# Expert weights asked for in four parts, feed-forward weights at later steps, one value projection moved to the start

## The chip, the cores and the metric

The kernel runs on all eight cores of one Trainium2 chip (two dies: cores 0 to 3 and cores 4 to 7). There is one launch. Each core computes the first layer for all 32 sequences, with its own four sequences first, and hands out the result of its own four only; the cores don't talk to each other. The metric is the device time of the slowest core in microseconds (us).

## The reference, cut to what matters

`x` is 32 sequences of 128 tokens with 128 features, `ctx_1024` a context of the same shape. Four residual blocks follow each other:

```python
x = x + L0_xattn(layernorm(x), ctx)   # cross attention, 16 heads of 8, biases on q, k, v and out
x = x + L0_ffn(layernorm(x))          # fake-quantised feed-forward: one scale from max|x| over ALL of x
x = x + L1_xattn(layernorm(x), ctx)   # cross attention with a causal mask
x = x + L1_ffn(layernorm(x))          # mixture of 16 experts (4 per token) and one shared expert
```

The scale of the quantised feed-forward block is a maximum over the whole batch. That is why each core runs the first attention block over all 32 sequences, and this is the longest part of the program. The experts' weights `w1`, `w3`, `w2` (16 matrices of 128x128 each, and a shared matrix `sw1`, `sw3`, `sw2`) are used only in the last block.

## The kernel before, in words

**Chunks and steps.** In `layer(0)` the 32 sequences are taken in 8 chunks of 4. The work is a software pipeline written out by hand over steps s = -12 to 37. At step s TensorE makes the scores of sequence s (`scores`, L548, two halves), the transposed scores of sequence s - 3 (`scores_T`, L567, four groups), the product with the values of sequence s - 4 (`product_v`, L594) and the later products of older sequences. VectorE takes the maxima of the scores (`maxima`, L871, two a step), ScalarE the exponentials (`probs`, L745, four a step).

**Pieces.** Each chunk c has four projections: keys (K), the turned normalised x (XT), queries (Q) and values (V). The table `PIECES` gives the step at which each is issued; its order is also the order in which ScalarE keeps them and counts them in `kept`. `piece` (L502 to L526) makes a piece on TensorE in a bank of PSUM, `keep_piece` copies it out on ScalarE, and `make_low` on VectorE makes a low half for K and Q. The pieces of chunk 0 have banks of their own (0, 1, 6, 5); every later piece uses bank 5, so that each must wait until the one before it is kept, and its low half made.

**The row of maxima.** The negated maxima of sequence b become one row of the queries' operand `QDW`: `turn_maxima` (L579), a copy by ScalarE (L751) and `store_maxima` (L758), a DMA of 4 KB that ScalarE issues at step b + 1. `scores_T(b, 0)` at step b + 3 waits for it.

**Queues.** SP issues, in the order of the steps, the loads of `x` and of the context (`load_ctx`, L326), the stores of keys and queries to scratch memory and their loads back (`KPB`, `QDW`), and one feed-forward weight per step (L394). GpSimd (POOL) normalises chunks, adds biases, and brings the experts' weights: `load_weights` asks for one kind (w1, w3 or w2) with two DMAs into `w_raw` (16 experts, 1024 KB, L463; the shared one, 64 KB, L464), and `split_weights` later splits it in two halves of columns into a high and a low part (L454, L456). In POOL's program the loads are at steps 6, 14 and 22 and the splits at 10, 14, 18, 22, 26 and 30. POOL is paced by `spread_done` (L850 on VectorE) at steps 6, 10, 14 and so on; between two of these it runs straight through.

**The start.** Before step 0 TensorE makes chunk 0's pieces and the biases (`turn_biases`, L629, L630). ScalarE copies the biases out as `BO` (L814) and this counts `biases_made`. After the first scores TensorE waits for it, since the fill matmuls that follow (`warm`, L1044) write the same bank 7.

Of the kernel before, what the change touches and what calls it, by code (L numbers as in the profile page):

```python
# [78 lines left out]
def build(nc, x, ctxT, w, consts, outT):  # L79
    ds = bass.ds  # L80
    with ExitStack() as top:
# [123 lines left out]
        def layer(L):  # L205
# [9 lines left out]
            if first:  # L215

                PIECES = [(p - 9, 0, p) for p in range(4)]
                PIECES += [(step, 1, p) for step, p in enumerate((K_PIECE, XT_PIECE, Q_PIECE, V_PIECE))]
                PIECES += [(4 * c + p - 5, c, p) for c in range(2, chunks) for p in range(4)]
                PIECES += [(4 * chunks + p - 5, chunks, p) for p in (K_PIECE, V_PIECE)]  # L220
            else:
                PIECES = []
# [14 lines left out]

            X_BY_ACT, X_BY_SP = (-9, -7), (2, 6, 10, 14)

            def load_x(eng, n):  # L240
# [10 lines left out]
            def piece_bank(c, p):  # L251

                return bank[(0, 1, 6, 5)[p]] if first and c == 0 else bank[5]

# [6 lines left out]
            with ExitStack() as own:  # L261
# [11 lines left out]
                if first:  # L273
                    CX = osb("CX", [P, 2, CT])
                    NWT = osb("NWT", [P, 2, 2, CB])
                    w_raw = osb("w_raw", [P, n_w])
                    w_in, w_split = sem("expert_weights_loaded"), sem("expert_weights_split")
                    cx_in = [sem(f"ctx_loaded{u}") for u in range(2)]
                    st0, agg0, xn1, pstep = sem("stats_in"), sem("moments_in"), sem("x_out_normed"), sem("norm_step")
                    spread, last_root = sem("k_spread"), sem("last_root")  # L280
                    act_spread = sem("k_spread_by_act")
                    stored_k = [sem(f"k_stored{u}") for u in range(2)]
# [35 lines left out]
                with nc.Block() as block:  # L318
                    @block.sync
                    def _(sp):  # L320
                        def load_ctx(c):
                            if c >= 2:

                                sp.wait_ge(piece_mm, order[c - 2, V_PIECE] + 1)
                            col = c % NC
                            sp.dma_start(CX[:, c % 2, :], ctxT[:, col * CT:(col + 1) * CT]).then_inc(cx_in[c % 2], 16)  # L326
# [47 lines left out]
                        for s in range(START, LAST):  # L374
                            for c in range(chunks + first):
                                if first and c >= 2 and s == 4 * c - 7:
                                    load_ctx(c)
# [12 lines left out]
                            if first and s in X_BY_SP:  # L390
                                load_x(sp, 2 + len(X_BY_ACT) + X_BY_SP.index(s))
                            if first and 0 <= s - 8 < len(ffn_loads):
                                dst, src = ffn_loads[s - 8]
                                sp.dma_start(dst, src).then_inc(ffn_in, 16)  # L394
# [7 lines left out]
                    def _(pool):  # L402
# [45 lines left out]
                        def split_weights(n, half):  # L448

                            a, b = (("w1", "sw1"), ("w3", "sw3"), ("w2", "sw2"))[n]  # L450
                            hi, lo = (part[:, n * n_w:(n + 1) * n_w] for part in (w_hi, w_lo))
                            cols = slice(half * n_w // 2, (half + 1) * n_w // 2)
                            pool.wait_ge(w_in, 32 * (n + 1))
                            nc.gpsimd.tensor_copy(hi[:, cols], w_raw[:, cols]).then_inc(w_split, 1)  # L454
                            pool.wait_ge(w_split, 4 * n + 2 * half + 1)
                            nc.gpsimd.tensor_tensor(lo[:, cols], w_raw[:, cols], hi[:, cols], ALU.subtract).then_inc(w_split, 1)  # L456

                        def load_weights(n):
                            a, b = (("w1", "sw1"), ("w3", "sw3"), ("w2", "sw2"))[n]
                            if n:  # L460
                                pool.wait_ge(w_split, 4 * n)
                            raw = w_raw[:, :].rearrange("p (e i) -> p e i", i=D)
                            pool.dma_start(raw[:, 0:E, :], w[a]).then_inc(w_in, 16)  # L463
                            pool.dma_start(raw[:, E, :], w[b]).then_inc(w_in, 16)  # L464

                        if first:
                            prepare_pool(pool, root)
                            for s in range(START, LAST + 3):
# [18 lines left out]
                                for n in range(3):  # L487
                                    for half in range(2):
                                        if s == 8 * n + 4 * half + 10:
                                            split_weights(n, half)  # L490
                                    if s == 6 + 8 * n:
                                        load_weights(n)
                            own_power(pool, last_root)
# [6 lines left out]
                    def _(pe):  # L500
                        def piece(c, p):
                            n = order[c, p]  # L502
                            u = q_slot(c)
                            out = piece_bank(c, p)
                            if not first or n >= 4:

# [8 lines left out]
                            if p == K_PIECE:  # L515
                                pe.wait_ge(cx_in[u], 16 * (c // 2 + 1))
                                ins = nc.tensor.matmul(out[:, :], WK[:, weights, :], CX[:, u, :], start=True, stop=True)  # L517
                            if p == V_PIECE:
                                for j in range(CB):
                                    ins = nc.tensor.matmul(out[:, j * D:(j + 1) * D], CX[:, u, j * S:(j + 1) * S],  # L520
                                                           WV[:, weights, :], start=True, stop=True)
# [48 lines left out]
                        def turn_maxima(b):  # L570
# [4 lines left out]
                            if first and b == 0:  # L575
                                pe.wait_ge(kept, order[0, XT_PIECE] + 1)
                            if first and b == 0:
# [1229 lines left out]
```

## Time and profile before

| | us |
|---|---|
| three runs | 305.21, 305.27, 308.71 (median 305.27) |
| profiled execution | 306.22 |
| span of its slowest core (core 1) | 304.4 |
| spans of all cores | 298.4 to 304.4 |
| PE / DVE / ACT / POOL busy on core 1 | 268.6 / 235.4 / 191.9 / 147.1 |

The span runs from the first to the last instruction of a core; the profiled execution is 1.82 us longer than its slowest span. The first layer ends at about 176 us of core 1's span, the quantised feed-forward block takes until about 226 us, the second attention until about 257 us, and the experts the rest. The page reports the slowest core; the trace can be asked about each of the eight. In the rows below a number in square brackets is the idle time of the engine ahead of an instruction, with what ended it; `xN` counts instructions of a merged row.

### The profile page before, as it was taken

What the parts mean: (1) busy time and instruction counts of PE and PEld (TensorE: products, weight loads), DVE (VectorE), ACT (ScalarE), POOL (GpSimd) and SP (SyncE); (2) the same over time, 40 slices, a digit from 0 to 9 for tenths busy, and PEclk for the clock granted to TensorE, in tenths of its full rate; (3) what the DMA queues carried; (4) which work ended last, traced back from release to release, by engine and by line L of the source; (5) the groups of instructions that cost most, each with busy time, mean ns of one, the idle gap of its engine ahead of it and who ended that gap; (6) DMA issues with size and microseconds to landing.
All of it is one profiled execution on the core that took longest, in us unless ns stands there. A gap on an engine that the chain in (4) does not pass through costs nothing. (4 is left out here: it accounts for less than half of the span.)

```text
span 304.4 us, 6969 instructions; the slowest of 8 cores (298.4 to 304.4 us)
## 1 busy us (share of the span) xinstructions
PE 268.6 (88%) x2420; PEld 164.8 (54%) x2420; DVE 235.4 (77%) x567; ACT 191.9 (63%) x401; POOL 147.1 (48%) x203
## 2 busy tenths in 40 slices
PE   8998999799999899998998829765589799999995
PEld 8763566466666576664655615321473257644442
DVE  3796699679999989999798964799757514697763
ACT  6436787668878777786777436998102574447553
POOL 8187507028589694878482211565321000205771
PEclk9999899989999999999999975999599999999999
DMA  7676516946363843428310000000002000000000
GB/s 165 183 201 174 124 29 151 268 122 184 86 180 102 224 136 107 124 57 250 106 55 3 1 3 0 1 0 0 2 0 82 24 3 2 1 2 0 0 3 34
DMA packets 25525, 24.27 MB, mean 80 GB/s; under 512 B 4001, under 2 KB 23650, under 8 KB 25106
## 3 DMA queue, kind: packets, MB, share of 16 engines
q1 hardware_dynamic: 21072, 18.91, 22.7%
q0 software_dynamic: 528, 3.34, 4.0%
q10 hardware_dynamic: 3890, 1.57, 2.1%
q8 instruction: 20, 0.33, 0.5%
q14 instruction: 15, 0.12, 0.1%
HBM read 16.33 MB, written 7.34 MB: 78 GB/s over the span
## 5 line engine op out<-in xcount | busy, mean ns | idle before, releaser
L871 DVE TENSOR_REDUCE M<-PS 128x8 bf16<-128x1024 f32 x72 | 87.2, 1215 | 10.2 <-PE PS L548 9.4
L745 ACT ACTIVATE PT<-PS 128x512 f32<-128x512 f32 x144 | 82.7, 600 | 15.7 <-PE PS L567 14.2
L567 PE MATMUL PS<-QDW,KPB 97*128 97x512 f16 x144 | 55.2, 393 | 4.6 <-DMA QDW<-MT 4.5
L594 PE MATMUL PS<-PT,VR 128*25 128x128 f32 x1152 | 39.8, 278 | 0.0
L1044 PE MATMUL PS<-onesf 128*128 128x128 f32 x204 | 33.2, 314 | 2.3 <-DVE onesf L1032 1.1
L1044 PEld LDWEIGHTS PS<-onesf 128*128 128x128 f32 x204 | 29.4, 222 | 4.9 <-issue 3.1
L594 PEld LDWEIGHTS PS<-PT,VR 128*25 128x25 f32 x1152 | 30.1, 105 | 2.5 <-issue 1.7
L548 PE MATMUL PS<-KD,HL 32*128 32x512 f16 x144 | 28.6, 389 | 1.3 <-DVE M L871 1.3
L417 POOL TENSOR_TENSOR NWT<-MV,CONST 128x4 f32<-128x4 f32 x14 | 2.8, 197 | 53.0 <-DVE KD L850 34.5
L567 PEld LDWEIGHTS PS<-QDW,KPB 97*128 97x128 f16 x144 | 13.5, 97 | 24.5 <-issue 21.0
L1502 POOL TENSOR_TENSOR HLE<-HE,HH 128x512 f16<-128x512 f32 x15 | 17.3, 1158 | 19.2 <-ACT HH L1618 19.1
L764 ACT COPY OT<-PS 128x256 f32<-128x256 f32 x36 | 13.4, 373 | 16.6 <-PE PS L594 16.6
L859 DVE RECIPROCAL REC<-PS 128x16 f32<-128x16 f32 x36 | 9.1, 253 | 16.5 <-PE PS L606 16.0
L606 PEld LDWEIGHTS PS<-packed,OT 128*128 128x128 f32 x144 | 19.1, 191 | 3.7 <-ACT OT L764 1.3
L606 PE MATMUL PS<-packed,OT 128*128 128x72 f32 x144 | 20.7, 265 | 0.4 <-ACT OT L764 0.4
L721 ACT ACTIVATE HL<-PS,packed 128x512 f16<-128x512 f32 x17 | 11.7, 687 | 12.4 <-PE PS L517 8.8
L1419 ACT ACTIVATE SL<-PS,SWX 128x512 f32<-128x512 f32 (+1 forms) x24 | 16.5, 746 | 0.3 <-PE PS L1371 0.2
L1371 PE MATMUL PS<-XQ,WGT 128*128 128x512 bf16 (+1 forms) x24 | 10.3, 428 | 6.8 <-ACT SL L1419 3.6
L154 POOL TENSOR_TENSOR RSTD<-VAR,CONST 128x3 f32<-128x3 f32 (+1 forms) x2 | 1.4, 708 | 29.7 <-DVE VAR L149 28.7
L548 PEld LDWEIGHTS PS<-KD,HL 32*128 32x128 f16 x144 | 6.9, 91 | 16.0 <-issue 7.9
L621 PE MATMUL PS<-packed,OF 128*128 128x128 f32 x72 | 14.8, 287 | 0.4 <-ACT OF L769 0.4
L418 POOL TENSOR_TENSOR NWT<-NWT,CONST 128x4 f32<-128x4 f32 x14 | 14.3, 1022 | 1.1
(225 smaller groups left out, 591.2 us busy)
## 6 DMA issues: line engine op xcount, KB each, us to landing
k_scratch<-HL SPq DMA_DIRECT2D x27, 128.0 KB, 2.7
q_scratch<-HL SPq DMA_DIRECT2D x27, 128.0 KB, 3.4
KPB<-k_scratch SPq DMA_DIRECT2D x9, 384.0 KB
QDW<-q_scratch SPq DMA_DIRECT2D x36, 96.0 KB
w_raw<-in_w POOLq DMA_DIRECT2D x3, 1024.0 KB, 6.5
CX<-in_ctxT SPq DMA_DIRECT2D x9, 256.0 KB, 4.4
X<-in_x SPq DMA_DIRECT2D x6, 256.0 KB, 4.4
QDW<-MT ACTq DMA_DIRECT2D x36, 4.0 KB, 2.6
```

What stands on the lines that cost most here:

```text
L418: link(nc.gpsimd.tensor_tensor(r, v, CONST[:, 1, :], ALU.pow))
L548: ins = nc.tensor.matmul(bank[at + k], HL[rows, u, q_hi, tok], KD[rows, u, :, tok], start=first, stop=True, tile_position=(rows.start, 0))
L567: nc.tensor.matmul(bank[2 + g % 2], KP[u][0:MROW + 1, g, tok], QD[u][0:MROW + 1, g, :, tok], start=first, stop=True).then_inc(st_mm, 1)
L594: ins = nc.tensor.matmul(bank[4][32 * c:32 * c + VS, half * S:(half + 1) * S], values[:, start:start + VS], PT[:, b % 2, n // HG, n % HG * ...
L606: ins = nc.tensor.matmul(bank[6][:, half * NP * VW:(half + 1) * NP * VW], OT[:, b % 2, half * S:(half + 1) * S], used_rows, start=True, st ...
L621: nc.tensor.matmul(bank[7][:, S:S + D], OF[:, b % 2, :], WO[:, L, :], start=True, stop=True).then_inc(proj, 1)
L745: nc.scalar.activation(PT[:, b % 2, g, :], bank[2 + g % 2], ACT.Exp, scale=SCALE).then_inc(exped, 1)
L764: nc.scalar.copy(OT[:, b % 2, :], bank[4][:, 0:2 * S]).then_inc(ot_kept, 1)
L871: nc.vector.tensor_reduce(M[:, b % 2, 2 * HG * half:2 * HG * (half + 1)], PS[:, at:at + 1024].rearrange("p (h t) -> p h t", t=S), AX.X, AL ...
L1044: nc.tensor.matmul(at, onesf[:, :], onesf[:, :], start=True, stop=True)
L1419: nc.scalar.activation(SL[0:rows, m % RING, :], bank[m % 2][0:rows, :], ACT.Silu, scale=SWX[0:rows, i:i + 1]).then_inc(silu, 1)
L1502: return engine.tensor_tensor(HL[:, j % SLOTS, :], hidden(j), HH[:, j % SLOTS, :], ALU.subtract)
```

## The change

Four edits, all of them in `layer(0)`:

1. The experts' weights of a kind are asked for in four DMAs (5, 4, 4 and 3 experts, the shared one behind the last) at steps 8n + 3, 8n + 5, 8n + 7 and 8n + 9. Each half of `w_raw` has a semaphore, the halves are cut after expert 9, and a part waits only for the split of its own half.
2. The eight feed-forward weight loads on SP move from steps 8 to 15 to steps 17, 18, 20, 21, 22, 24, 25 and 26.
3. The value piece of chunk 1 moves from step 3 to step -5, into bank 6 (the bank of chunk 0's turned x).
4. The context of chunk 2 is loaded at step -3 where it was step 1, and a context load waits for both pieces that read the slot.

```diff
-                PIECES += [(step, 1, p) for step, p in enumerate((K_PIECE, XT_PIECE, Q_PIECE, V_PIECE))]
+                PIECES += [(-5, 1, V_PIECE)]
+                PIECES += [(step, 1, p) for step, p in enumerate((K_PIECE, XT_PIECE, Q_PIECE))]
...
+            FFN_LOAD_STEPS = (17, 18, 20, 21, 22, 24, 25, 26)
...
+                if first and (c, p) == (1, V_PIECE):
+                    return bank[6]
...
+                    W_PARTS = [slice(0, 5), slice(5, 9), slice(9, 13), slice(13, E)]
+                    W_HALVES = [slice(0, 9 * D), slice(9 * D, n_w)]
...
-                                sp.wait_ge(piece_mm, order[c - 2, V_PIECE] + 1)
+                                sp.wait_ge(piece_mm, max(order[c - 2, K_PIECE], order[c - 2, V_PIECE]) + 1)
...
-                                if first and c >= 2 and s == 4 * c - 7:
+                                if first and c >= 2 and s == (-3 if c == 2 else 4 * c - 7):
...
-                            cols = slice(half * n_w // 2, (half + 1) * n_w // 2)
-                            pool.wait_ge(w_in, 32 * (n + 1))
+                            cols = W_HALVES[half]
+                            pool.wait_ge(w_in[half], (32, 48)[half] * (n + 1))
...
-                                pool.wait_ge(w_split, 4 * n)
+                                pool.wait_ge(w_split, 4 * (n - 1) + 2 * half + 2)
...
-                            pool.dma_start(raw[:, 0:E, :], w[a]).then_inc(w_in, 16)
-                            pool.dma_start(raw[:, E, :], w[b]).then_inc(w_in, 16)
+                            pool.dma_start(raw[:, experts, :], w[a][:, experts, :]).then_inc(w_in[half], 16)
+                            if part == len(W_PARTS) - 1:
+                                pool.dma_start(raw[:, E, :], w[b]).then_inc(w_in[half], 16)
...
-                                    if s == 6 + 8 * n:
-                                        load_weights(n)
+                                    for part in range(len(W_PARTS)):
+                                        if s == 8 * n + 2 * part + 3:
+                                            load_weights(n, part)
...
-                            if not first or n >= 4:
+                            if not first or n > 4:
...
-                                pe.wait_ge(kept, order[0, XT_PIECE] + 1)
+                                pe.wait_ge(kept, order[1, V_PIECE] + 1)
```

**TensorE, from the biases to the first scores, and at step 3.** L548 and L559 are the scores, L567 and L578 the transposed scores, L520 and L531 a value piece, L517 and L526 a key piece, L1044 and L1055 fill matmuls, L579 and L590 the turned maxima (the lines move down by 7 to 11 in the changed file). Before:

```order
L630 MATMUL PS<-bor,onesf 128x128
L548 MATMUL PS<-KD,HL 128x512 x2
L1044 MATMUL PS<-onesf 128x128 x3
...
L579 MATMUL PS<-packedb,M 16x128
L548 MATMUL PS<-KD,HL 128x512 x2
L567 MATMUL PS<-QDW,KPB 128x512
L520 MATMUL PS<-packed,CX 128x128 x4
L517 MATMUL PS<-CX,packed 128x512
L567 MATMUL PS<-QDW,KPB 128x512
```

After:

```order
L641 MATMUL PS<-bor,onesf 128x128
L531 MATMUL PS<-packed,CX 128x128 x4
L559 MATMUL PS<-KD,HL 128x512 x2
L1055 MATMUL PS<-onesf 128x128 x3
...
L590 MATMUL PS<-packedb,M 16x128
L559 MATMUL PS<-KD,HL 128x512 x2
L578 MATMUL PS<-QDW,KPB 128x512
L526 MATMUL PS<-CX,packed 128x512
L578 MATMUL PS<-QDW,KPB 128x512
```

The value piece now stands between the biases and the first scores, and at step 3 the key piece of chunk 2 follows the transposed scores directly.

**ScalarE, at the same place.** L721 and L732 keep the queries of chunk 0, L729 and L740 keep values, L814 and L825 keep the biases, L816 and L827 belong to the feed-forward scale. Before, then after:

```order
L721 ACTIVATE HL<-PS,packed 128x512
L814 COPY BO<-PS 128x256
L816 ACTIVATE SIG<-clips 128x2
```

```order
L732 ACTIVATE HL<-PS,packed 128x512
L740 COPY VR<-PS 128x64x8
L825 COPY BO<-PS 128x256
L827 ACTIVATE SIG<-clips 128x2
```

The copy of the values stands ahead of the copy of the biases.

**POOL, steps 2 to 6.** L445 and L451 add biases to a chunk of x, L417 to L425 (L423 to L431) normalise a chunk, L463, L464 (L470, L472) are the weights' DMAs. Before, then after:

```order
L445 TENSOR_TENSOR X<-X,BO 128x512
L417 TENSOR_TENSOR NWT<-MV,CONST 128x4
...
L425 TENSOR_TENSOR XN<-XN,NWT 128x512
L445 TENSOR_TENSOR X<-X,BO 128x512
L463 DMA w_raw<-in_w 128x2048
L464 DMA w_raw<-in_sw 128x128
```

```order
L451 TENSOR_TENSOR X<-X,BO 128x512
L470 DMA w_raw<-in_w 128x640
L470 DMA w_raw<-in_w 128x512
L423 TENSOR_TENSOR NWT<-MV,CONST 128x4
...
L431 TENSOR_TENSOR XN<-XN,NWT 128x512
L451 TENSOR_TENSOR X<-X,BO 128x512
L470 DMA w_raw<-in_w 128x512
L470 DMA w_raw<-in_w 128x384
L472 DMA w_raw<-in_sw 128x128
```

The four parts stand in two pairs: two parts behind one another ahead of the normalisation of step 6, and two parts with the shared expert where the whole load was.

## Rows read from the trace of the kernel before

**Rows 1.** Spans and mean granted clock of three cores.

```profile
core 1: 304.4 us, clock 0.961
...
core 3: 299.0 us, clock 0.959
...
core 6: 304.1 us, clock 0.955
```

**Rows 2.** Timeline of PE, core 1: start, us, instruction, idle before and its end.

```profile
59.84 0.51 PE L567 MATMUL PS<-QDW,KPB 97*128 97x512 f16 x1 [2.23 <-DMA QDW<-MT]
...
106.66 0.38 PE L567 MATMUL PS<-QDW,KPB 97*128 97x512 f16 x1 [0.81 <-DMA QDW<-MT]
...
143.31 0.38 PE L567 MATMUL PS<-QDW,KPB 97*128 97x512 f16 x1 [1.48 <-DMA QDW<-MT]
```

**Rows 3.** Timeline of DVE, core 1: first maxima of steps 10, 11, 14, 15.

```profile
57.83 1.21 DVE L871 TENSOR_REDUCE M<-PS 128x8 bf16<-128x1024 f32 x1
...
66.44 1.21 DVE L871 TENSOR_REDUCE M<-PS 128x8 bf16<-128x1024 f32 x1
...
79.48 1.21 DVE L871 TENSOR_REDUCE M<-PS 128x8 bf16<-128x1024 f32 x1
...
84.08 1.21 DVE L871 TENSOR_REDUCE M<-PS 128x8 bf16<-128x1024 f32 x1
```

**Rows 4.** One window, core 1: length, busy times, granted clock, DMA share, GB/s.

```profile
60.00:61.00 1.00, 1.00 (x4) 0.43 (x3) 0.11 (x1) 0.60 (x1) 0.00 (x0) 0.50 0.95 296
```

**Rows 5.** DMA issues in windows at 51.74, 81.57, 99.21 us: KB, us to landing.

```profile
QDW<-MT ACTq DMA_DIRECT2D x1, 4.0 KB, 7.9
...
QDW<-MT ACTq DMA_DIRECT2D x1, 4.0 KB, 2.3
...
QDW<-MT ACTq DMA_DIRECT2D x1, 4.0 KB, 7.3
```

**Rows 6.** Timeline of POOL, core 1, steps 2 to 6.

```profile
33.65 1.27 POOL L445 TENSOR_TENSOR X<-X,BO 128x512 f32<-128x512 f32 x1
44.83 0.20 POOL L417 TENSOR_TENSOR NWT<-MV,CONST 128x4 f32<-128x4 f32 x1 [9.91 <-DVE KD L850]
...
50.94 0.77 POOL L463 DMA_DIRECT2D w_raw<-in_w  x1
```

**Rows 7.** Timeline of PE, core 1: first value piece, first fill, step 3.

```profile
8.56 1.05 PE L520 MATMUL PS<-packed,CX 128*128 128x128 f32 x8
...
15.07 0.94 PE L1044 MATMUL PS<-onesf 128*128 128x128 f32 x6 [0.24 <-ACT BO L814]
...
27.14 1.13 PE L520 MATMUL PS<-packed,CX 128*128 128x128 f32 x8
28.98 1.86 PE L517 MATMUL PS<-CX,packed 128*128 128x512 f32 x2 [0.71 <-ACT VR L729]
```

**Rows 8.** Timeline of ACT, core 1: first values kept, biases kept.

```profile
9.65 0.63 ACT L729 COPY VR<-PS 128x512 f32<-128x512 f32 x1 [0.20 <-PE PS L520]
...
14.65 0.37 ACT L814 COPY BO<-PS 128x256 f32<-128x256 f32 x1 [0.78 <-PE PS L630]
```

**Rows 9.** Timeline of DVE, core 4: first maxima of steps 3 and 5.

```profile
25.10 1.22 DVE L871 TENSOR_REDUCE M<-PS 128x8 bf16<-128x1024 f32 x1 [0.74 <-PE PS L548]
...
35.46 1.21 DVE L871 TENSOR_REDUCE M<-PS 128x8 bf16<-128x1024 f32 x1
```

**Rows 10.** Timeline of DVE, core 6: first maxima of steps 3, 5, 10, 11.

```profile
25.95 1.23 DVE L871 TENSOR_REDUCE M<-PS 128x8 bf16<-128x1024 f32 x1 [0.74 <-PE PS L548]
...
38.72 1.22 DVE L871 TENSOR_REDUCE M<-PS 128x8 bf16<-128x1024 f32 x1
...
60.06 1.21 DVE L871 TENSOR_REDUCE M<-PS 128x8 bf16<-128x1024 f32 x1
...
68.41 1.21 DVE L871 TENSOR_REDUCE M<-PS 128x8 bf16<-128x1024 f32 x1
```

**Rows 11.** Timeline of PE, core 3: the only wait for the row.

```profile
57.78 0.38 PE L567 MATMUL PS<-QDW,KPB 97*128 97x512 f16 x1 [1.00 <-DMA QDW<-MT]
```

More of the change, by code:

```diff
@@ L276, in layer @@
                     w_raw = osb("w_raw", [P, n_w])
-                    w_in, w_split = sem("expert_weights_loaded"), sem("expert_weights_split")
+                    w_in, w_split = [sem(f"expert_weights_loaded{half}") for half in range(2)], sem("expert_weights_split")
+                    W_PARTS = [slice(0, 5), slice(5, 9), slice(9, 13), slice(13, E)]
+                    W_HALVES = [slice(0, 9 * D), slice(9 * D, n_w)]
                     cx_in = [sem(f"ctx_loaded{u}") for u in range(2)]
@@ L391, in _ @@
                                 load_x(sp, 2 + len(X_BY_ACT) + X_BY_SP.index(s))
-                            if first and 0 <= s - 8 < len(ffn_loads):
-                                dst, src = ffn_loads[s - 8]
+                            if first and s in FFN_LOAD_STEPS:
+                                dst, src = ffn_loads[FFN_LOAD_STEPS.index(s)]
                                 sp.dma_start(dst, src).then_inc(ffn_in, 16)
@@ L456, in split_weights, with load_weights @@
                             nc.gpsimd.tensor_tensor(lo[:, cols], w_raw[:, cols], hi[:, cols], ALU.subtract).then_inc(w_split, 1)
-                        def load_weights(n):
+                        def load_weights(n, part):
                             a, b = (("w1", "sw1"), ("w3", "sw3"), ("w2", "sw2"))[n]
+                            half, experts = part // 2, W_PARTS[part]
                             if n:
-                                pool.wait_ge(w_split, 4 * n)
+                                pool.wait_ge(w_split, 4 * (n - 1) + 2 * half + 2)
                             raw = w_raw[:, :].rearrange("p (e i) -> p e i", i=D)
-                            pool.dma_start(raw[:, 0:E, :], w[a]).then_inc(w_in, 16)
-                            pool.dma_start(raw[:, E, :], w[b]).then_inc(w_in, 16)
+                            pool.dma_start(raw[:, experts, :], w[a][:, experts, :]).then_inc(w_in[half], 16)
+                            if part == len(W_PARTS) - 1:
+                                pool.dma_start(raw[:, E, :], w[b]).then_inc(w_in[half], 16)
                         if first:
@@ L518, in piece @@
                             if p == V_PIECE:
+                                if first and c == 1:
+                                    pe.wait_ge(cx_in[u], 16)
                                 for j in range(CB):
```

## The prediction

> **What bounds the kernel now.** I read four views, in this order. First the list of cores: the metric is the slowest core, and the slowest, core 1, has 304.4 us, core 6 nearly as much, core 3 only 299.0 [rows 1]. Something costs some cores 5 us that it does not cost others, although all run the same program. Second, the timeline of TensorE on core 1 in the first layer, for its gaps. TensorE and VectorE fill each other's time there, and the large gaps have one cause: the transposed scores wait three times for the row of maxima, a DMA of 4 KB, for 2.23, 0.81 and 1.48 us [rows 2]. Third, the first maxima of each step on VectorE, which show what such a gap costs in the end. Step 10 took 66.44 - 57.83 = 8.61 us, while step 14, at the same place in its chunk, took 84.08 - 79.48 = 4.60 [rows 3]. So the gap of 2.23 us cost 4.01 us, because after it the granted clock was 0.50 of 2.4 GHz, the lower of its two levels (1.2 GHz) [rows 4]. The two shorter gaps brought no such fall and I count them as they stand. Core 1 loses 4.01 + 0.81 + 1.48 = 6.30 us to this row.
>
> Fourth, the DMA view, asked for the moment of a single row. The row issued at 51.8 us took 7.9 us to land, the one at 99.2 took 7.3, and one at the place of the second in another chunk took 2.3 [rows 5]. The first came less than 1 us behind POOL's request for 1024 KB of experts' weights at 50.94 [rows 6]; the other two slow rows have the same neighbour. I read from this how long a row may take: 7.9 - 2.23 = 5.67 us at step 10, and 7.3 - 0.81 = 6.49 at step 20. A row that lands sooner costs nothing.
>
> **The change part by part.**
>
> *The weights in four parts.* The steps 3 and 5 do not pace POOL, which runs on from the biases that end at 33.65 + 1.27 us and then idles 9.91 us until 44.83 [rows 6]. So the parts go out in pairs: 576 KB at about 35 us, then 512 KB at 50.94, where 1088 KB stood, and so on: six bursts of about half the size for three. A whole burst added 7.3 - 2.3 = 5.0 to 7.9 - 2.3 = 5.6 us to a row's landing [rows 5]. If the addition goes with the bytes, 576 of 1088 KB add 5.6 x 0.53 = 3.0, and the row lands after 5.3 us. That is 0.4 us inside the tightest allowance, 5.67. So I take all three stalls as gone and no new one, 6.30 us on core 1. The bounds are 0 (rows as late as before) and 6.30. The nine further issues cost POOL about 9 x 0.77 us [rows 6], in its idle stretches like the one of 9.91; if that cover were gone, a chunk would be normalised 1 to 2 us later, and its turning is several steps behind.
>
> *The feed-forward weights.* In time they stood behind the first burst; now they fall to steps 17 to 26. They free the DMA engines at step 10, which the half burst above does not count. Their reader is VectorE at step 31; the last is issued at step 26, some 5 x 4.6 = 23 us ahead [rows 3], and a load of any kind in the rows lands within 8. At nothing. Behind them on SP stand stores and loads of keys and queries, for which TensorE never waited (its DMA waits are those of rows 2 and nothing else). The earlier context load is behind the queries' store and ahead of the keys' load on SP: at nothing for the same reason.
>
> *The value piece at step -5.* At the start it costs. Ahead of the fill matmuls at 15.07 [rows 7] came the copy of the biases at 14.65 [rows 8]. Now TensorE makes the value piece first, 1.05 us [rows 7], then ScalarE copies it, 0.63, and then the biases, 0.37 [rows 8]. With the biases' products ending near 14.4 the fill starts at 14.4 + 1.05 + 0.63 + 0.37 = 16.45: 1.4 us later, and the first three steps with it, since TensorE and VectorE both are full there. At step 3 it saves: from the start of the value piece at 27.14 to the key piece that had to wait for its copy at 28.98 are 1.84 us [rows 7]. Net gain 1.84 - 1.4 = 0.44. Bounds: 1.84 gained if slack in the start swallows the delay; 1.4 lost if the key piece then waits just as long for VectorE's low half.
>
> *The clock at step 3.* On core 1 the key piece after that wait ran 1.86 us [rows 7], on its way to the lower clock. Core 6 needed 38.72 - 25.95 = 12.77 us for steps 3 and 4 [rows 10], core 4 only 35.46 - 25.10 = 10.36 [rows 9]: 2.41 us lost on core 6. The gap of 0.71 us for the value copy goes; the wait of 0.7 us for the maxima just before stays. I take the clock as kept, so 2.41 on core 6; bounds 0 and 2.41.
>
> **The sum**, on the profiled execution, core by core, since the slowest decides:
>
> - core 1: 304.4 - 6.30 - 0.44 = 297.7 (less if its clock at step 3 is kept too)
> - core 6: its step 10 took 68.41 - 60.06 = 8.35, so 3.75 too much [rows 10]: 304.1 - 3.75 - 2.41 - 0.44 = 297.5
> - core 3: it waited once, 1.00 [rows 11]: 299.0 - 1.00 - 0.44 = 297.6
>
> They meet at 297.6, and the remaining cores, slow before for the same stalls, should come in below. With the 1.82 us around the span that is 299.4, against 306.22. The median of the runs stood 0.95 below the profiled execution, which would make 298.5. Part of that 0.95 was the stalls' own chance, so I say 299.0.
>
> **The rivals.**
>
> *The allowance is just missed.* 0.4 us is little. If two of the half bursts still make a row late, at step 7 or 10, by as much as core 3's 1.00 us [rows 11] or somewhat more, with the clock kept, 2 to 3 us come back: about 301.5. For it: the addition of 5.6 us is one core's, and others waited longer at step 10. Against it: the second part of a pair is requested 0.7 us after the first, partly behind the row. Chance 0.20.
>
> *The row is late for another reason than the bytes ahead of it.* Its few packets would share the engines by turns with those of the weights, so that the size of the burst would not matter and only the traffic as a whole (keys, queries, context) would. Then the stalls stay and core 1 keeps 304.4 - 0.44 = 304.0; with 1.82 - 0.95 that is 304.9. By the Trainium skill, "DMA: Bandwidth & Descriptors", section "Queues, rings and completion order", each DMA engine goes round the queues that have work, packet by packet. Taken alone that gives this rival, 304.9. Against it stand the rows: at like places in the chunk a row took 2.3 us without a burst and 7.3 to 7.9 behind one [rows 5]. Chance 0.10.
>
> *The start loses more than step 3 gives back.* The key piece still waits for VectorE, the 1.4 us stay, and a core still falls to the lower clock: core 6 at 304.1 - 3.75 + 1.4 = 301.8, 302.6 as a time. Against it: the low half it waits for was made before 27.14, when the value piece began with the same wait. Chance 0.05.
>
> *Slower: each half burst holds a row as long as a whole one.* If the delay belongs to a request and not to its bytes, six bursts stall where three did: twice 6.30 on core 1, and 1.4 us at the start, 304.4 + 6.30 + 1.4 = 312.1, or 313 as a time. It decides from the point at which half-burst rows land later than 5.67 us at four or more of the six places. Against it: in between, with nothing but other requests on the queues, rows of 2.3 us are seen [rows 5]. Chance 0.03.
>
> That the parts don't do what the words say, going out in pairs and not singly, is in the forecast.
>
> **How the numbers follow.** The forecast has 0.62, the rivals 0.20, 0.10, 0.05 and 0.03. The forecast's own range goes from 298.5 - 1.4 = 297.1 (the start's delay swallowed) to 300.3 (0.9 us of the clock or of a stall left). The range to hold 8 in 10 takes in the just-missed allowance and the lost start, up to 302.6; it leaves out the second and the last rival. A measurement of this kernel can tell about 2% from no change, so faster means under 0.98 x 305.27 = 299.2. That cuts the forecast in two: I put 0.7 of it below, 0.43, and 0.03 of the just-missed case. Faster 0.46, within 2% 0.51, slower 0.03.
>
> **What would show it.** On the slowest core's TensorE no wait for the row of maxima over 0.3 us at steps 7, 10, 16, 20, 24 and 28, and rows behind a pair of parts landing in 4 to 5.7 us. Steps of 4.2 to 4.6 us throughout from step 8. The first fill at about 16.4 us, and the first maxima of step 3 1.2 to 1.4 later than before, those of step 5 0.4 earlier than core 4's. Spans of all cores within 2 us of each other. Wrong if the waits remain, if steps 3 and 4 still take over 10.4 us together, or if a wait of VectorE or TensorE for POOL appears.

## The result, and the profile after

The changed kernel takes 303.77 us (median of 20 runs, 300.38 to 315.12), the kernel before 305.96 (median of 20, 305.21 to 309.71). The ratio is 0.989, with an interval of 0.986 to 0.9919: about 1% faster, where 299.0 us (some 2%) was predicted, and above the top of the predicted range, 302.6. Two of the 20 runs (307.03 and 315.12) count as slow, and the ratio leaves such runs out.

Half of the forecast is to be seen at once. The group of the transposed scores, on the page of the changed kernel (line, engine, operation, tiles, count | busy, mean ns | idle time ahead and what ended most of it), has lost its waits for the row of maxima:

```profile
L578 PE MATMUL PS<-QDW,KPB 97*128 97x512 f16 x144 | 54.8, 389 | 0.3 <-ACT PT L756 0.2
```

This is core 1, which before waited 2.23, 0.81 and 1.48 us there [rows 2]. But the slowest core still has 302.1 us, and the cores did not come together. The list of cores of the changed kernel (span, mean granted clock), to set beside [rows 1]:

```profile
core 1: 302.1 us, clock 0.955
core 2: 297.1 us, clock 0.971
core 3: 300.5 us, clock 0.966
core 4: 297.4 us, clock 0.971
...
core 7: 300.5 us, clock 0.966
```

Five cores have 297.1 to 298.5, which is the forecast; cores 1, 3 and 7 have 2 to 4 us more. In the other runs that the ratio compares it is the same picture with other cores: the fastest core has 295.5 to 297.6 us, the slowest 298.6 to 302.9.

**Where core 1 loses it.** The first maxima of steps 0, 1, 3 and 5 on VectorE (start, duration, instruction), which answer to [rows 9] and [rows 10], first on core 1 and then on core 4:

```profile
16.96 1.23 DVE L882 TENSOR_REDUCE M<-PS 128x8 bf16<-128x1024 f32 x1 [0.60 <-PE PS L559]
...
23.62 1.23 DVE L882 TENSOR_REDUCE M<-PS 128x8 bf16<-128x1024 f32 x1 [2.51 <-PE PS L559]
...
30.39 1.23 DVE L882 TENSOR_REDUCE M<-PS 128x8 bf16<-128x1024 f32 x1 [0.74 <-PE PS L559]
...
38.85 1.22 DVE L882 TENSOR_REDUCE M<-PS 128x8 bf16<-128x1024 f32 x1
```

```profile
16.41 1.22 DVE L882 TENSOR_REDUCE M<-PS 128x8 bf16<-128x1024 f32 x1 [0.60 <-PE PS L559]
...
20.36 1.23 DVE L882 TENSOR_REDUCE M<-PS 128x8 bf16<-128x1024 f32 x1 [0.73 <-PE PS L559]
...
26.78 1.22 DVE L882 TENSOR_REDUCE M<-PS 128x8 bf16<-128x1024 f32 x1 [0.61 <-PE PS L559]
...
35.36 1.21 DVE L882 TENSOR_REDUCE M<-PS 128x8 bf16<-128x1024 f32 x1
```

From step 0 to step 1 core 4 needs 20.36 - 16.41 = 3.95 us and core 1 needs 6.66. From step 3 to step 5 both need about 8.5 (38.85 - 30.39 = 8.46 and 8.58), where core 4 needed 10.36 before [rows 9] and core 6 12.77 [rows 10]. So step 3 gave what was forecast and more, and the start of core 1 took it back. The cores also begin apart: these first maxima of step 0 stand at 16.41 to 17.80 on the eight cores (15.35 to 16.55 before). TensorE's timeline there, core 1 first, then core 5 for the same work (start, duration, instruction, idle time before and what ended it):

```profile
16.52 0.39 PE L559 MATMUL PS<-KD,HL 32*128 32x512 f16 x2
17.57 1.65 PE L1055 MATMUL PS<-onesf 128*128 128x128 f32 x6 [0.65 <-ACT BO L825]
19.14 0.61 PE L559 MATMUL PS<-KD,HL 32*128 32x512 f16 x2
...
21.12 1.92 PE L526 MATMUL PS<-CX,packed 128*128 128x512 f32 x2
```

```profile
16.85 0.39 PE L559 MATMUL PS<-KD,HL 32*128 32x512 f16 x2
17.89 0.94 PE L1055 MATMUL PS<-onesf 128*128 128x128 f32 x6 [0.65 <-ACT BO L825]
18.75 0.39 PE L559 MATMUL PS<-KD,HL 32*128 32x512 f16 x2
...
19.84 1.02 PE L526 MATMUL PS<-CX,packed 128*128 128x512 f32 x2
```

Both cores wait 0.65 us for the biases' copy `BO`; before, that wait was 0.24 [rows 7]. After it the same fill matmuls take 1.65 us on core 1 and 0.94 on core 5, the same key piece 1.92 and 1.02. The windows of core 1 (length, busy times and counts of PE, weight load, DVE, ACT and POOL, then the granted clock as a share of 2.4 GHz, DMA share, GB/s) show why:

```profile
16.00:18.00 2.00, 1.35 (x10) 0.93 (x9) 1.37 (x3) 0.98 (x3) 1.34 (x3) 0.87 0.71 196
18.00:20.00 2.00, 2.00 (x9) 1.34 (x9) 0.59 (x3) 0.00 (x0) 1.61 (x6) 0.50 0.83 142
...
22.00:24.00 2.00, 2.00 (x6) 0.60 (x5) 0.38 (x1) 0.69 (x1) 1.94 (x2) 0.50 0.75 160
24.00:26.00 2.00, 2.00 (x16) 1.59 (x16) 2.00 (x4) 0.27 (x1) 2.00 (x1) 0.93 0.63 168
```

The clock is at 0.50, that is 1.2 GHz, from about the end of the wait (17.57 us) until about 24 us; core 5 has 1.00 in all these windows. Core 3 fell for a shorter time (5.51 us from step 0 to step 1).

And why the wait grew: ScalarE of core 1 in the changed kernel copies the values first and the biases behind them, where before the biases' copy stood alone [rows 8]:

```profile
16.63 0.62 ACT L740 COPY VR<-PS 128x512 f32<-128x512 f32 x1 [1.86 <-PE PS L531]
17.14 0.38 ACT L825 COPY BO<-PS 128x256 f32<-128x256 f32 x1
```

**What is left of the rows.** Core 7 still waits at step 10, and its row took 7.0 us to land. TensorE's timeline, and the DMA view of the moment at which that row is issued (KB, us to landing):

```profile
58.53 0.38 PE L578 MATMUL PS<-QDW,KPB 97*128 97x512 f16 x1 [1.32 <-DMA QDW<-MT]
```

```profile
w_raw<-in_w POOLq DMA_DIRECT2D x1, 192.0 KB, 5.7
w_raw<-in_sw POOLq DMA_DIRECT2D x1, 64.0 KB, 6.8
QDW<-MT ACTq DMA_DIRECT2D x1, 4.0 KB, 7.0
```

The rows at this place landed after 6.7 to 8.7 us on the eight cores before (mean 7.7) and after 4.6 to 7.0 now (mean 5.4). The row that step 7 waits for went the other way: the first pair of parts now goes out ahead of it, and it landed after 1.6 to 3.2 us before (mean 2.5) and after 4.2 to 5.4 now (mean 4.9).

**The end of the layer.** On cores 1 and 7 the stretch from step 31 to the maximum over the batch takes 26.13 us instead of the 25.03 of most others. Both kernels have a wait of 1.07 us there; on core 1 the granted clock is at its lower level behind it, as a row of TensorE's timeline and a window show:

```profile
157.44 0.27 PE L590 MATMUL PS<-packedb,M 128*16 128x128 bf16 x1 [1.07 <-DVE OQ L872]
```

```profile
158.00:160.00 2.00, 2.00 (x30) 1.31 (x23) 1.36 (x7) 0.38 (x2) 0.00 (x0) 0.50 0.00 0
```

### The profile page after: what moved, and what is told of

It reads as the page before. It is cut to its first block and busy times, and to the rows that moved or that the text cites. A ratio compares the mean times of both kernels' runs of the same rounds, so it can differ in the third digit from the quotient of the medians.

```text
span 302.1 us, 6977 instructions; the slowest of 8 cores (297.1 to 302.1 us)
## 1 busy us (share of the span) xinstructions
PE 271.1 (90%) x2420; PEld 168.4 (56%) x2420; DVE 234.5 (78%) x567; ACT 191.7 (63%) x401; POOL 152.2 (50%) x212
## 5 line engine op out<-in xcount | busy, mean ns | idle before, releaser
L578 PE MATMUL PS<-QDW,KPB 97*128 97x512 f16 x144 | 54.8, 389 | 0.3 <-ACT PT L756 0.2
L1055 PE MATMUL PS<-onesf 128*128 128x128 f32 x204 | 35.8, 331 | 2.7 <-DVE onesf L1043 1.1
L1055 PEld LDWEIGHTS PS<-onesf 128*128 128x128 f32 x204 | 31.9, 238 | 5.6 <-issue 3.5
L559 PE MATMUL PS<-KD,HL 32*128 32x512 f16 x144 | 28.4, 391 | 1.4 <-DVE M L882 1.4
L423 POOL TENSOR_TENSOR NWT<-MV,CONST 128x4 f32<-128x4 f32 x14 | 2.8, 196 | 44.6 <-DVE KD L861 21.5
L578 PEld LDWEIGHTS PS<-QDW,KPB 97*128 97x128 f16 x144 | 13.4, 97 | 19.7 <-issue 17.2
L870 DVE RECIPROCAL REC<-PS 128x16 f32<-128x16 f32 x36 | 9.1, 253 | 17.0 <-PE PS L617 16.4
L732 ACT ACTIVATE HL<-PS,packed 128x512 f16<-128x512 f32 x17 | 11.7, 687 | 14.4 <-PE PS L526 10.8
L559 PEld LDWEIGHTS PS<-KD,HL 32*128 32x128 f16 x144 | 6.8, 91 | 16.4 <-issue 8.3
L762 ACT ACTIVATE MT<-PS 16x128 f16<-16x128 f32 x36 | 9.1, 252 | 9.5 <-PE PS L590 9.5
```

What stands on the lines that cost most here:

```text
L559: ins = nc.tensor.matmul(bank[at + k], HL[rows, u, q_hi, tok], KD[rows, u, :, tok], start=first, stop=True, tile_position=(rows.start, 0))
L578: nc.tensor.matmul(bank[2 + g % 2], KP[u][0:MROW + 1, g, tok], QD[u][0:MROW + 1, g, :, tok], start=first, stop=True).then_inc(st_mm, 1)
L1055: nc.tensor.matmul(at, onesf[:, :], onesf[:, :], start=True, stop=True)
```

## The experiments

Two explanations stood against each other. In the first, A in the texts below, the wait of 0.65 us for the biases lets the clock of one or two cores fall at the start, and since the slowest of eight sets the time, nearly every run pays for it. In its main rival, B, the start is harmless and the rows of maxima, still late in some cores, hold the time. Each expectation says itself what its letters stand for.

**Without the moved value piece.** The changed kernel, with edits 3 and 4 (value piece and context) taken back.

```diff
-                PIECES += [(-5, 1, V_PIECE)]
-                PIECES += [(step, 1, p) for step, p in enumerate((K_PIECE, XT_PIECE, Q_PIECE))]
+                PIECES += [(step, 1, p) for step, p in enumerate((K_PIECE, XT_PIECE, Q_PIECE, V_PIECE))]
...
```

> The changed kernel with the value piece of chunk 1 back at step 3 in bank 5 and the context of chunk 2 back at step 1; the weights in four parts and the late feed-forward loads stay. Theory A (in the changed kernel TensorE idles 0.65 us at the start for the copy of the biases, behind the copy of the values; in some cores the clock falls there, and the slowest of eight carries it): the first fill again at 15 to 16 us with an idle of 0.24, the first step 3.0 us in all cores and no fall of the clock before step 3; steps 3 and 4 cost 10.4 us, up to 12.8 in a core whose clock falls there, as before the change; no row of maxima waited for over 1.4 us. Time 300.5 to 302.5, that is 1.5 to 3 us under the changed kernel's 303.8. Theory B (the missing gain sits in the weights' half bursts and the feed-forward loads, the value piece is innocent): 303.5 to 304.5, as the changed kernel.

Measured: 303.15 us, ratio 0.9871 (0.982 to 0.9923), the same as the changed kernel within the intervals. The start is as before: 0.24 us of wait and 3.03 us from step 0 to step 1 on all cores. But three cores (4, 6, 7) need 12.76 to 12.90 us for steps 3 and 4, the other five 10.37. On core 4 TensorE's timeline has the old wait for the values' copy, and the key piece behind it at twice its time; on core 5 it waits for a row at step 7, which the DMA view shows landing after 8.1 us:

```profile
28.85 2.08 PE L523 MATMUL PS<-CX,packed 128*128 128x512 f32 x2 [0.71 <-ACT VR L735]
```

```profile
46.34 0.38 PE L573 MATMUL PS<-QDW,KPB 97*128 97x512 f16 x1 [2.42 <-DMA QDW<-MT]
```

```profile
QDW<-MT ACTq DMA_DIRECT2D x1, 4.0 KB, 8.1
```

So the edits of the weights, 1 and 2, carry the gain of the change as far as these runs can tell. The moved value piece neither adds nor costs anything that they show: it takes one place at which a core can fall to the lower clock, step 3, and puts another in its stead, the start. The time is 0.65 us above A's range and 0.35 below B's. What A left out can be seen: three cores fell at step 3 and not one, and the slowest, core 7, lost another 0.6 us at steps 5 to 8, where it waited for a row; core 5 lost 3.65 there.

**The biases' copy first.** The changed kernel with two copies of ScalarE exchanged: the biases are copied as soon as they are made, while TensorE makes the value piece.

```diff
+                            if first and s == -5:
+                                act.wait_ge(biases_mm, 1)
+                                nc.scalar.copy(BO[:, :, :], bank[7][:, 0:2 * D]).then_inc(biases_made, 1)
                             for c, p in at_step.get(s, []):
                                 keep_piece(c, p)
...
-                                act.wait_ge(biases_mm, 1)
-                                nc.scalar.copy(BO[:, :, :], bank[7][:, 0:2 * D]).then_inc(biases_made, 1)
```

> The changed kernel with the biases' copy put ahead of the values' copy on ScalarE; nothing else. Theory A: the fill at the start no longer waits, it begins at about 15.9 us directly behind the first scores, the first step is 3.0 to 3.3 us on all cores, step 4 begins 0.5 to 1 us earlier than in the changed kernel, no core's clock falls before step 3. Time 298.5 to 300.5. Theory B: only the 0.5 to 1 us of the earlier start, 302.8 to 303.3.

Measured: 299.83 us (299.59 to 300.32), ratio 0.9779 (0.9739 to 0.9819): faster than the changed kernel and than the one before, with intervals that don't touch. TensorE's timeline of core 1, to set beside the one above, and ScalarE's:

```profile
16.61 0.39 PE L559 MATMUL PS<-KD,HL 32*128 32x512 f16 x2
16.93 0.94 PE L1056 MATMUL PS<-onesf 128*128 128x128 f32 x6
...
18.89 1.02 PE L526 MATMUL PS<-CX,packed 128*128 128x512 f32 x2
```

```profile
15.63 0.37 ACT L821 COPY BO<-PS 128x256 f32<-128x256 f32 x1 [0.78 <-PE PS L641]
16.71 0.62 ACT L740 COPY VR<-PS 128x512 f32<-128x512 f32 x1 [0.72 <-PE PS L531]
```

The fill follows the scores with no wait, the key piece takes 1.02 us, and all eight cores need 3.23 us from step 0 to step 1. The spans are 295.9 to 297.8 us, within 2 us of each other. What remains are rows that are late at other places: core 2 waits 1.66 us at step 3 for a row that took 6.5 (its line is below), core 4 waits 1.81 at step 7, and the slowest, core 5, waits four times, 0.63 to 1.21 us.

```profile
27.26 0.59 PE L578 MATMUL PS<-QDW,KPB 97*128 97x512 f16 x2 [1.66 <-DMA QDW<-MT]
```

**The gap filled.** The order of the copies stays, and TensorE runs further fill matmuls, into a bank that nobody uses then, ahead of its wait.

```diff
+                                warm(3, bank[3][:, 0:P])
                                 pe.wait_ge(biases_made, 1)
```

> The changed kernel with three more fill matmuls into bank 3 ahead of TensorE's wait for the biases at step 0: the start is as late as in the changed kernel or 0.1 to 0.3 us later, but TensorE is busy until then. Theory A, its part on the clock: the idle of 0.65 us goes to 0 or nearly, the clock falls on no core at the start, the slowest core lies near the others: 299.5 to 301.5. If the lateness alone were the cause, 303.8 to 304.1. Theory B: 303.8.

Measured: 302.78 us, ratio 0.9851 (0.9806 to 0.9895). The delay of the start stays (3.95 us from step 0 to step 1), but now on all eight cores, and no clock falls there: this part is as A said. The time is above A's, and with the intervals it can't be told from the changed kernel's. The slowest core, 1 with 301.0 us, lost 3.1 us at steps 5 to 8 (16.09 instead of 13.01) behind a late row, core 4 lost 3.3; TensorE's timeline and the DMA view of core 4, in which a load of the context stands beside the row:

```profile
44.82 0.38 PE L578 MATMUL PS<-QDW,KPB 97*128 97x512 f16 x1 [2.10 <-DMA QDW<-MT]
```

```profile
w_raw<-in_w POOLq DMA_DIRECT2D x1, 256.0 KB, 7.0
CX<-in_ctxT SPq DMA_DIRECT2D x1, 256.0 KB, 8.2
QDW<-MT ACTq DMA_DIRECT2D x1, 4.0 KB, 7.8
```

So in these runs the fall at the start is not the whole of the lost time: taking it away alone gave 1.0 us in the median, and biases first gave 3.9, of which 0.72 is the shorter first step (3.23 instead of 3.95).

**The moved value piece alone.** The kernel before, with edits 3 and 4 only: the weights in one load, the feed-forward weights at steps 8 to 15.

```diff
-                PIECES += [(step, 1, p) for step, p in enumerate((K_PIECE, XT_PIECE, Q_PIECE, V_PIECE))]
+                PIECES += [(-5, 1, V_PIECE)]
+                PIECES += [(step, 1, p) for step, p in enumerate((K_PIECE, XT_PIECE, Q_PIECE))]
...
-                                if first and c >= 2 and s == 4 * c - 7:
+                                if first and c >= 2 and s == (-3 if c == 2 else 4 * c - 7):
                                     load_ctx(c)
...
```

> The kernel before with the move of the value piece and of the context alone; the weights in one request at steps 6, 14, 22 and the feed-forward loads at steps 8 to 15. Theory A: the three stalls of the row of maxima as before (step 10 up to 8.9 us), steps 3 and 4 at 8.5 us, the idle of 0.65 us at the start with a fall of the clock in one to three of the eight cores (a first step of 5 to 7 us there): 306 to 308, the same or up to 1% slower than before. Theory B: the move gives or costs nothing, 305.5 to 306.

Measured: 305.87 us, ratio 0.9984 (0.995 to 1.0018). No gain, within half a per cent: B's number. The profile has A's mechanism all the same: steps 3 to 5 at 8.45 us on seven cores, and at the start two cores, 1 and 5, with 5.51 and 6.67 us from step 0 to step 1. Steps 10, 20 and 28 still have waits, at step 10 shorter ones (5.02 to 7.94 us for the step, 5.80 to 8.96 before). What A had too high was the loss: against the kernel before, the falls at the start take the place of falls at step 3, where 1.0 to 2.5 us were lost, and that is near the 1.6 to 2.7 us of the first step here.

**Paced weights.** Nothing paces POOL between step 3 and step 5, so the first pair of parts goes out as early as POOL comes to it. Here POOL waits, before the first of all parts, until twelve maxima are made (step 5 done), first in the kernel with the biases first and then in the changed kernel.

```diff
                             if n:
                                 pool.wait_ge(w_split, 4 * (n - 1) + 2 * half + 2)
+                            elif part == 0:
+                                pool.wait_ge(maxed, 12)
```

> Biases first, as in the run of that name, and POOL waits for both maxima of step 5 before it asks for the first pair of parts: the pair goes out at 39 to 40 us, when the stores and loads of keys and queries around 33 to 38 us are over, where it was 35 to 37. Theory A2 (two losses: the clock at the start, and the row of step 5, which lands 7 to 8 us after its issue behind the first pair in some cores and is allowed 5.7): no core waits for a row at step 7, layer-one spans of all cores within 2 us, 298.3 to 299.4. Rival C (the wait moves on to the row of step 6 or 7, since the bytes are the same): 299.8 to 300.5, as without the pacing.

Measured: 300.56 us, ratio 0.9809 (0.9774 to 0.9844). The waits at step 7 are gone (none above 0.19 us), but core 4 now waits 1.68 us at step 10, and steps 3 and 4 have waits of 1.24 and 0.82. The expected gain over the kernel with the biases first did not come. The time, just above rival C's range, and the wait that moved on to step 10 speak for C.

> The changed kernel with the pacing of the first pair alone; the biases' copy stays behind the values'. Theory A2: the clock still falls at the start in one or two cores of eight, waits at step 7 are gone: 302 to 303.5, the larger part of the loss is the start. If the first pair were the larger part: 299.5 to 301.5.

Measured: 303.85 us, ratio 0.9878 (0.9822 to 0.9934), a little above A2's range. The six times stand at two levels: four at 303.84 to 303.89, two at 299.63 and 300.93. The profiled execution is of the upper level and has core 3 with 6.67 us from step 0 to step 1. Its TensorE timeline repeats that of core 1 above nearly to the hundredth:

```profile
17.58 1.65 PE L1057 MATMUL PS<-onesf 128*128 128x128 f32 x6 [0.65 <-ACT BO L827]
...
21.14 1.92 PE L528 MATMUL PS<-CX,packed 128*128 128x512 f32 x2
```

The other three executions of the upper level have such a core too, with 302.0 or 302.1 us and a mean granted clock of 0.955, as core 3 has here, and the two of the lower level have none. That no core fell at the start in those two fits this, but no trace shows their starts. Core 6, with a wait of 1.53 us at step 10 and the lower clock after it (7.84 us for the step), reached 301.9 in the same execution: a late row cost as much where the clock fell behind it.

**Gap filled and weights paced.** Both edits on the changed kernel.

> The gap at the start filled with matmuls and the first pair of parts paced behind the maxima of step 5. The filled run alone came out 2 us above what the clock theory said, while no core's clock fell at the start; two cores waited 1.9 and 2.1 us for the row at step 7. If those waits were its rest: no fall at the start, no wait over 0.3 us at step 7, 300 to 301.3, which is the lower of the two levels seen in the run paced without the filling (299.6 to 300.9 in two rounds, 303.9 in four). If something else holds it: 302.5 to 303.

Measured: 301.25 us, ratio 0.984 (0.9815 to 0.9866), at the upper end of what was expected. The start is clean (3.95 us on all cores), steps 5 to 8 too (13.01 to 13.14). The profiled execution is the longest of the five, 304.14. Its slowest core is core 5 with 302.3, mainly by step 10, which took it 8.07 us instead of 4.79, and by 1.1 us at the end of the layer; TensorE's timeline:

```profile
58.86 0.59 PE L580 MATMUL PS<-QDW,KPB 97*128 97x512 f16 x1 [1.76 <-DMA QDW<-MT]
```

**Four variants of the kernel with the biases first.** They ask what makes the remaining rows late. First two requests per kind (9 experts; 7 and the shared one) in place of four, so the same bytes at the same times:

```diff
-                    W_PARTS = [slice(0, 5), slice(5, 9), slice(9, 13), slice(13, E)]
+                    W_PARTS = [slice(0, 9), slice(9, E)]
...
```

> Biases first, and each kind's weights in two requests (9 experts; 7 experts and the shared one) at the places of the two pairs: the same bytes at the same places, one request for two and 3.5 to 4.5 KB per partition where it was 1.5 to 2.5. If bytes make the row late: 299.5 to 300.5, waits at steps 7 and 10 as with four. If the size of the pieces does: rows later by 1 us and more, 300.5 to 302. If the number of requests does: rows earlier, 298.5 to 299.4.

Measured: 300.95 us, ratio 0.982 (0.9782 to 0.9858). Four requests or two make no difference that these runs can tell. The time lies in the range that stood for the size of the pieces, but the profile has no later rows at steps 7 and 10 (steps 5 to 8 take at most 13.16 us, step 10 at most 5.10); two cores wait 1.71 and 1.82 us at step 3.

The feed-forward weights back at steps 8 to 15:

```diff
-                            if first and s in FFN_LOAD_STEPS:
-                                dst, src = ffn_loads[FFN_LOAD_STEPS.index(s)]
+                            if first and 0 <= s - 8 < len(ffn_loads):
+                                dst, src = ffn_loads[s - 8]
```

> Biases first, with the eight feed-forward loads back at steps 8 to 15. If they mattered at step 10: the row issued at step 8 lands 0.5 to 1.5 us later there, step 10 takes 6 to 7 us in some cores, 300.3 to 301.5. If not: 299.5 to 300.3, as with the late loads.

Measured: 301.0 us, ratio 0.9833 (0.9789 to 0.9877). The time lies in the range that stood for a loss at step 10, but only one core waited there, 0.56 us; three waited 1.50 to 1.97 at step 3, two of them for the row and one for the load of the queries. So edit 2 is worth little if anything; the intervals overlap.

The context of chunk 2 back at step 1, without and with the pacing:

```diff
-                                if first and c >= 2 and s == (-3 if c == 2 else 4 * c - 7):
+                                if first and c >= 2 and s == 4 * c - 7:
                                     load_ctx(c)
```

> Biases first, with the context of chunk 2 loaded at step 1 again and not at step -3. In the biases-first runs three or four of eight cores wait 0.6 to 2.0 us at step 3 for the row of sequence 0, which lands 6 to 6.6 us after its issue and is allowed 5.0. If the early context (256 KB ahead of the keys' and queries' first loads) makes it late: the row lands in 3.5 to 4.6 us as in the kernel before, no core waits for it, steps 3 and 4 take 8.5 us everywhere, 299.0 to 299.7. If the earlier pace alone does it: the same waits, 299.8 to 300.6.

> Biases first, context at step 1 and the first pair paced: all three corrections. If their effects add: no wait for a row over 0.5 us before step 10, slowest core 297.0 to 298, 298.7 to 299.5, the fastest of all. If the late context collides with the rows of steps 1 and 2 in place of the row of step 0, or the paced pair with the burst at step 7: 299.8 to 300.6.

Measured: 301.71 us, ratio 0.9844 (0.9803 to 0.9885), and 300.8 us, ratio 0.9833 (0.981 to 0.9855). Neither is better than the early context, and both are above all ranges that were expected. In the second the waits stand at 30.5 to 31 us (0.33 to 0.95 on five cores) and at step 10 (1.43 and 1.49 on two). The effects don't add up. That each edit only moves the moment at which rows and large transfers meet would fit this, and is not shown.

## Why the prediction was wrong

**The clock** is the first step that failed: "I take the clock as kept", and the cost of the value piece at the start, 1.4 us, holds no clock. It is kept at step 3, on every core (8.45 to 8.58 us from step 3 to step 5). But the wait was not removed, it was moved. The copy that TensorE waited for at step 3 now stands on ScalarE ahead of the biases' copy, for which TensorE waits at the start, and 0.65 us of waiting there had the same consequence as 0.71 us had at step 3. Counted over the profiled cores: with the wait of 0.65 us, 5 of 24 cores fell to the lower clock (the changed kernel, the value piece alone, the paced one); with that wait filled, 0 of 16; with the biases first, 0 of 40; with the wait of 0.24 us, 0 of 16. With the wait of 0.71 at step 3 it was 5 of 16 (the kernel before and the one without the moved value piece). A fall at the start cost 1.6 to 3.1 us. The prediction worked out the length of the delayed start and gave its clock no price.

On core 1 the whole difference can be followed: predicted 297.7, measured 302.1. The first maxima of step 5 stand at 38.85 where 36.48 - 0.44 was forecast, 2.8 us later; steps 5 to 8 and step 10 took 0.1 and 0.26 longer; the end of the layer 1.1. Together 4.3. In the 2.8 stands a gain of 1.0 that the forecast left out: core 1 itself had needed 11.37 us for steps 3 and 4 before, 1.0 more than core 4. The 0.26 is a misreading, too: step 14 was taken as a step 10 without a stall, but such a step 10 takes 4.79, so the stall there had cost 3.8 us and not 4.01.

How the 4.8 us between the forecast and the result divide over falls of the clock, the later start and late rows is not shown. Filling the gap took the median from 303.77 to 302.78, and with the first pair paced from 303.85 to 301.25; biases first took them to 299.83 and 300.56. That the fall at the start is a large part rests on these, on the 5 of 24 cores and on the two levels of the paced kernel.

**Weights in four parts** is the second. It is right in mechanism and in the mean size: the rows of step 10 land after 5.4 us in the mean, 5.3 was estimated; core 1 has no wait left, and steps 20 and 28 take 4.4 us on every core. It is wrong in taking the mean for all eight cores, "all three stalls as gone and no new one". In the changed kernel and its variants some cores have rows of 7.0 to 8.1 us at step 7 or step 10, which cost 0.9 to 3.7 us each, and those at step 7 are new. The rival that saw the allowance just missed is true of these, and its 2 to 3 us was their size. For the rival of packets taking turns: the Trainium skill ("DMA: Bandwidth & Descriptors", section "Queues, rings and completion order") has the engines go round the queues packet by packet. Alone that would have left the rows where they were; half the bytes brought them from 7.7 to 5.4 us. They land after 5.2 us in the mean without the moved value piece, 5.2 with the feed-forward weights early and 5.5 with two requests, while with the moved value piece alone, and whole loads, they take 6.7. So the bytes ahead do count. Pacing the first pair gave step 7 its early row back (2.3 to 2.9 us in the mean of the four paced kernels), while single rows of 7.1 to 7.5 us stayed at step 10. What makes such a single row late was not settled: fewer requests, the feed-forward weights and the context were each tried and none told itself apart.

**The feed-forward weights** at nothing: right, nobody waits for them.

**The value piece at step -5.** The saving at step 3 was close: 1.84 us forecast, 10.36 - 8.45 = 1.91 measured on most cores. The cost at the start was mis-sized: on core 4, which had no fall, the fill begins 1.97 us later (15.04 to 17.01), and the first maxima of step 5 come 0.1 us earlier than before instead of 0.44. The rival named for this, a start that loses more than step 3 gives back, had 302.6 us and a chance of 0.05; its number and that of the packets, 304.9, are the nearest, both within 1.2 us of the result. Its mechanism was half right: a core still falls, but because of the biases' copy and not because the key piece waits for VectorE.

**The sum.** It was made for the three cores of one execution that had been slow, and each was forecast at 297.6. That is about what five cores of eight did, and 297.8 is the slowest core of the kernel with the biases first. The time of the changed kernel is the largest of eight draws, in each of which a late begin, a fall at the start, a late row, a fall at the end of the layer or the longer of two lengths of the quantised block (last section) may come up. The prediction summed what one core loses with certainty, and left out what any of eight may lose.

**The forecast signs.** No wait for the row above 0.3 us on the slowest core: so it was. Steps of 4.2 to 4.6 us from step 8: so it was at steps 20 and 28, with 3.91 at step 9 and 4.79 at step 10 where no row was late. The fill at 16.4 us: it came at 17.0 to 18.4. The first maxima of step 3 1.2 to 1.4 us later: 1.68 on core 4 (26.78 after 25.10). Spans within 2 us of each other: 5 us, and this sign showed the miss first.

## What to carry to other kernels

When an instruction that fills a gap is moved, look at what stands behind it on every engine at its new place: a small copy that TensorE waits for may have come to stand behind a large one that it does not wait for, and two copies exchanged were worth 1.1% of the time here (ratios of 0.989 and 0.9779). Where TensorE's clock can fall after a wait, price the wait by the matmuls behind it at half speed and not by its own length, and where several cores run the same program, ask what can befall any one of them, since the slowest decides. Cutting a large load into parts that are spread in time made the small transfers behind it shorter in the mean here (7.7 to 5.4 us), and others longer, ahead of which a part came to stand (2.5 to 4.9); the largest of many still has to fit the allowance.

## What the runs showed of the hardware that was not expected

A wait of 0.65 us in one place was followed by the clock of 1.2 GHz in 5 of 24 cores and by nothing in 19, with the same instructions ahead of it and behind it; what sets one core apart from another was not found. Where it fell at the start of the changed kernel, it stayed down until some 22 us (core 3) or 24 us (core 1).

The wait of 1.07 us at the end of the layer, which all kernels have, cost about 1.1 us in 12 of 88 profiled cores of the changed kernel and its variants, and in none of the eight cores of the kernel before. The quantised feed-forward block takes either 33.65 or 34.85 us, on 5 and 3 cores before, and 34.83 on all eight in the changed kernel; both lengths come up again in the variants. The clock sets them apart: over the 34.83 us from the block's first matmul the granted clock is 0.89 with the shorter and 0.84 with the longer, on every profiled core. Windows of the kernel before, core 0 (shorter), then core 1 (longer):

```profile
176.27:211.10 34.83, 21.78 (x94) 10.79 (x96) 26.69 (x41) 27.91 (x50) 14.45 (x15) 0.89 0.00 1
```

```profile
180.78:215.61 34.83, 22.97 (x93) 11.03 (x94) 26.51 (x40) 28.22 (x50) 14.42 (x15) 0.84 0.00 1
```

The three cores that the prediction summed had the longer one before, so it does not enter their difference; what makes the clock stay down longer on one core than on another was not found.
